# Reordering the ramp, the loop and the last batch of a gated cross-attention kernel

## The chip, the cores and the metric

The kernel runs on one core of a Trainium2 chip. The metric is device microseconds of one execution, input loads and output stores included; lower is better. PE is the matmul engine, DVE the vector engine, ACT the scalar engine, POOL the GpSimd engine, and SP the engine that issues all DMAs here.

## The reference

Eight batches of 512 queries attend to 64 keys each (keys and values are the same projection), then pass a small quantised feed-forward layer. Both blocks are residual and gated by a tanh.

```python
def attend(q, k, v, mask, Wq, bq, Wo, bo):          # 16 heads of 16
    qh, kh, vh = (split_heads(t @ Wq.T + bq) for t in (q, k, v))
    scores = einsum('bhqd,bhkd->bhqk', qh, kh) / sqrt(16)
    p = softmax(where(mask == 0, -1e9, scores))
    return merge_heads(einsum('bhqk,bhkd->bhqd', p, vh)) @ Wo.T + bo

x = x + tanh(g_xattn) * attend(layernorm(x), ctx, ctx, mask, Wq, bq, Wo, bo)
x = x + tanh(g_ffn) * (fp8(layernorm(x).bf16 / s_in) @ fp8(W / s_k) * s_in * s_k + bias)
```

x is 8 x 512 x 256 in float32, ctx 8 x 64 x 256.

## The kernel before

Each engine has its own instruction stream, written out by hand as a list of calls; the streams meet only in semaphores. Every engine works strictly in the order of its list, so a wait holds up everything behind it on the same engine. B is 8 batches, TILES the 4 tiles of 128 queries, HALVES the 2 halves of the 256 features.

For a batch f the steps are these. first_stats (DVE) takes mean and variance, first_deviation (POOL) the inverse deviation, first_norm (ACT) writes z. z_transpose (PE) turns one half of z into a PSUM bank, front_ps; zt_copy (ACT) evicts it; q_project (PE) projects one half of the queries into the same bank, q_float (DVE) adds the bias and evicts it, and q_high (ACT) rounds a copy. scores_by_query(f, t) (PE) makes the scores of tile t, and row_max (DVE) takes the maximum over the keys; two PSUM buffers, score[0] and score[1], alternate. split_max (DVE), negmax_transpose (PE) and shift_copy (ACT) bring the maxima into the layout by key. scores_by_key(c, m) (PE) makes the scores again with keys as rows, the maximum subtracted; exp (ACT, four calls) writes the probabilities; weigh_values(c, m) (PE) makes values and denominators; weighed_copy (ACT) evicts them. The denominators then go through DMAs: move_denominators, reciprocals (DVE), store_reciprocals, spread_reciprocals; attend (POOL) multiplies. out_project (PE) and residual (DVE) end the attention. second_stats (DVE), second_deviation (POOL), second_norm (ACT), u_transpose (PE), u_quantise (ACT), ffn (PE), y_scale (ACT), add_bias and output (DVE) make the feed-forward part, all of it through the one bank rear_ps; store (SP) writes a batch out.

The loop runs i from 0 to B - 2 and is a software pipeline: iteration i holds the softmax of batch c = i, the scores of f = i + 1, the front of g = i + 2 and h = i + 3, out_project of r = i - 1, and the feed-forward part of t = i - 2. Ahead of it stands a ramp for batch 0, 1 and 2; behind it the last batch, whose denominators are transposed on PE (last_den_transpose, last_rden_transpose) and not moved by DMA. prepare_scales and prepare_ffn (DVE) quantise the feed-forward weights once. SP issues the loads at the start in the order of its list. Where an instruction group carries a line, L917 is q_project, L942 and L948 are scores_by_query, L969 to L974 scores_by_key, L955 negmax_transpose, L909 z_transpose, L986 weigh_values, L1028 out_project, L1064 last_out_project, L460 first_norm, L468 second_norm, L535 shift_copy, L751 residual, L762 output, L804 last_output, L405 add_output_bias, L679 to L693 prepare_ffn.

## Time and profile before

| | |
|---|---|
| median of 3 runs | 226.33 us (225.02 to 227.1) |
| the profiled execution, its own time | 227.24 us |
| its span, first to last instruction | 225.4 us |
| PE busy | 170.8 us, 76% |
| DVE busy | 128.5 us, 57% |
| ACT busy | 130.2 us, 58% |
| POOL busy | 90.0 us, 40% |
| mean granted TensorE clock | 0.931 |

Times in rows are microseconds from the start of the span. The profiled execution took 227.24 us by its own count, 1.84 us more than its span, and 0.91 us more than the median. An engine's busy share is an average over three unlike stretches: the ramp to about 36 us, seven iterations of the loop to 176 us, and the last batch.

### The profile page before, as it was taken

What the parts mean: (1) busy time and instruction counts of PE and PEld (TensorE: products, weight loads), DVE (VectorE), ACT (ScalarE), POOL (GpSimd) and SP (SyncE); (2) the same over time, 40 slices, a digit from 0 to 9 for tenths busy, and PEclk for the clock granted to TensorE, in tenths of its full rate; (3) what the DMA queues carried; (4) which work ended last, traced back from release to release, by engine and by line L of the source; (5) the groups of instructions that cost most, each with busy time, mean ns of one, the idle gap of its engine ahead of it and who ended that gap; (6) DMA issues with size and microseconds to landing.
All of it is one profiled execution on the core that took longest, in us unless ns stands there. A gap on an engine that the chain in (4) does not pass through costs nothing. (4 is left out here: it accounts for less than half of the span.)

```text
span 225.4 us, 3529 instructions
## 1 busy us (share of the span) xinstructions
PE 170.8 (76%) x1156; PEld 85.5 (38%) x1156; DVE 128.5 (57%) x275; ACT 130.2 (58%) x225; POOL 90.0 (40%) x110
## 2 busy tenths in 40 slices
PE   0586555986978999997997999799968546784851
PEld 0242411342345345524642563365245211253630
DVE  2043789466278727965693697269456700147564
ACT  2332704676775599479937974973695335332352
POOL 0628133470537369067508633490344114004110
PEclk9999975899999999999999999999999958799785
DMA  6989700001241140135016211601340151002005
GB/s 202 264 219 356 177 0 0 4 3 28 59 116 26 28 145 4 34 100 158 13 39 163 85 29 29 186 6 29 91 124 14 34 149 51 0 0 94 0 0 186
DMA packets 17649, 18.28 MB, mean 81 GB/s; under 512 B 4192, under 2 KB 13664, under 8 KB 17632
## 3 DMA queue, kind: packets, MB, share of 16 engines
q1 hardware_dynamic: 17632, 18.07, 28.5%
q8 instruction: 9, 0.15, 0.3%
q14 instruction: 8, 0.07, 0.1%
HBM read 11.57 MB, written 4.42 MB: 71 GB/s over the span
## 5 line engine op out<-in xcount | busy, mean ns | idle before, releaser
L718 DVE TENSOR_REDUCE negmax<-score 128x16 f32<-128x1024 f32 x32 | 38.4, 1222 | 40.8 <-PE score L948 40.8
L485 ACT ACTIVATE probs<-score 128x1024 f32<-128x1024 f32 x32 | 31.0, 1015 | 21.1 <-PE score L974 21.1
L375 POOL TENSOR_SCALAR vare<-mv 128x4 f32<-128x4 f32 x15 | 3.8, 255 | 85.2 <-DVE mv L815 57.7
L917 PE MATMUL front_ps<-zT,wq 128*128 128x512 f32 x64 | 33.1, 641 | 1.6 <-DVE qf L713 0.9
L1028 PE MATMUL rear_ps<-wo,att 128*128 128x256 f32 x112 | 27.2, 386 | 4.8 <-POOL att L395 1.8
L395 POOL TENSOR_TENSOR att<-rden_wide,pv 128x512 f32<-128x512 f32 x14 | 17.5, 1273 | 20.6 <-DMA rden_wide<-rden_scratch 20.6
L1028 PEld LDWEIGHTS rear_ps<-wo,att 128*128 128x128 f32 x112 | 20.5, 190 | 12.4 <-issue 8.2
L460 ACT ACTIVATE z<-x_all,minus_mean,rstd 128x256 f32<-128x256 f32 x32 | 16.5, 594 | 12.2 <-POOL minus_mean L381 12.2
L468 ACT ACTIVATE u<-x_all,minus_mean,rstd 128x256 bf16<-128x256 f32 x28 | 14.5, 588 | 9.9 <-POOL minus_mean L381 9.8
L480 ACT ACTIVATE q_hi<-qf 128x512 fp32r<-128x512 f32 x16 | 10.0, 624 | 17.3 <-DVE qf L713 17.3
L971 PE MATMUL score<-qf,k_pairs 32*128 32x512 f32 x128 | 19.4, 676 | 0.0
L405 POOL TENSOR_TENSOR x_all<-x_all,bo_tg 128x1024 f32<-128x1024 f32 x8 | 19.1, 2384 | 0.0
L948 PE MATMUL score<-k_hi,q_hi 64*128 64x256 f32 x128 | 18.0, 370 | 0.0
L371 POOL TENSOR_SCALAR mbias<-mask_ti 128x512 bf16<-128x512 int32 x8 | 15.6, 1946 | 5.0 <-PE score L974 3.7
L917 PEld LDWEIGHTS front_ps<-zT,wq 128*128 128x128 f32 x64 | 11.3, 197 | 15.9 <-issue 15.0
L942 PE MATMUL score<-cb,mbias 64*128 64x512 bf16 x64 | 12.5, 385 | 6.0 <-ACT probs L485 5.6
L713 DVE TENSOR_SCALAR qf<-front_ps,bq 128x512 f32<-128x512 f32 x16 | 11.8, 739 | 8.6 <-PE front_ps L917 8.6
L377 POOL TENSOR_TENSOR rstd<-vare,minus_half 128x4 f32<-128x4 f32 x15 | 15.9, 1060 | 1.3
L986 PE MATMUL pv_ps<-probs,v_ones 64*32 64x512 f32 x112 | 15.2, 600 | 0.3 <-ACT weighed L514 0.3
L986 PE MATMUL den_ps<-probs,v_ones 64*32 64x512 f32 x112 | 15.2, 601 | 0.0
L756 DVE TENSOR_TENSOR yb<-y,bias_b 128x512 bf16<-128x512 bf16 x14 | 5.2, 397 | 17.2 <-ACT y L540 17.2
L751 DVE SCALAR_TENSOR_TENSOR x_all<-rear_ps,tgate,x_all 128x512 f32<-128x512 f32 x14 | 10.5, 749 | 7.6 <-PE rear_ps L1028 7.5
(103 smaller groups left out, 289.4 us busy)
## 6 DMA issues: line engine op xcount, KB each, us to landing
rden_wide<-rden_scratch SPq DMA_DIRECT2D x14, 256.0 KB
out_dram<-x_all SPq DMA_DIRECT2D x7, 512.0 KB, 5.9
x_all<-in_x_dram SPq DMA_DIRECT2D x1, 2560.0 KB, 15.4
mask_ti<-in_mask_t_dram SPq DMA_DIRECT2D x16, 128.0 KB, 5.3
pv<-weighed SPq DMA_DIRECT2D x56, 32.0 KB, 2.0
x_all<-in_x_dram SPq DMA_DIRECT2D x3, 512.0 KB, 7.0
ctxT<-in_ctx_t_dram SPq DMA_DIRECT2D x1, 512.0 KB, 6.3
out_dram<-x_all SPq DMA_DIRECT2D x2, 256.0 KB, 2.1
```

The lines of the kernel that those rows point to most:

```text
L371: pool.tensor_scalar(mbias[p][:], mask_ti[p][:], 0.0, MASKED, ALU.is_equal, ALU.mult).then_inc(mt_ready, 1)
L377: pool.tensor_tensor(result[:], first[:], minus_half[:], ALU.pow).then_inc(result_done, 1)
L395: pool.tensor_tensor(att[:, m], rden_wide[:, m], pv[r % 2][:, m], ALU.mult).then_inc(att_ready, 1)
L405: pool.tensor_tensor(x_all[:, f], x_all[:, f], bo_tg[:].unsqueeze(1).broadcast_to((P, TILES, D)), ALU.add).then_inc(xres_ready, 1)
L460: ins = nc.scalar.activation(z[:, n], x_all[:, e, n], ACT.Identity, bias=minus_mean[:, n:n + 1], scale=rstd[:, n:n + 1])
L485: nc.scalar.activation(probs[:, 2 * g:2 * g + 2], score[g % 2][:, :].rearrange("p (a s) -> p a s", a=2), ACT.Exp, scale=float(DK) ** -0.5) ...
L718: nc.vector.tensor_reduce(negmax[:, n], score[n % 2][:, :].rearrange("p (h j) -> p h j", h=H), AX_X, ALU.max, negate=True).then_inc(max_do ...
L917: ins = mm(front_ps[:, :], wq[:, k, m * P:(m + 1) * P], zT[:, k], start=(k == 0), stop=(k == HALVES - 1))
L948: ins = mm(dst, q_hi[rows, m, q_cols], k_hi[p][rows, m].rearrange("p i j -> p (i j)"), start=False, stop=(m == 1))
L971: mm(dst[j], k_pairs[p][pairs[j], m].rearrange("p h j -> p (h j)"), qf[p][pairs[j], m], start=False, stop=False)
L986: ins = mm((pv_ps, den_ps)[q][32 * j:32 * j + 32, :], v_ones[c % 2][rows, pair], probs[rows, pair], start=True, stop=True)
L1028: ins = mm(dst, att[:, m, t * P:(t + 1) * P], wo[:, m], start=(m == 0), stop=(m == HALVES - 1))
```

## The change

The work is nearly the same; its order and its PSUM banks are not.

- **Ramp.** x of batch 0 is loaded in two halves, the keys of batch 0 apart from the rest, and the loads are put in another order: mask 0 ahead of the second constants, x of batches 1 and 2 earlier, wo behind them. The keys of batch 0 are projected alone (project_first_keys), those of the other seven later between the score tiles (project_rest_of_keys, evicted by ACT in rest_of_keys). The first z is made by DVE tile by tile (first_z, from mean and inverse deviation) and transposed tile by tile into two banks; ACT and DVE evict one each. The two query projections of batch 0 go to two banks of their own, and ACT rounds q straight from PSUM (first_q_high). first_norm(2), which makes the z of batch 2, moves from ahead of shift_copy(0) to behind the first two exp calls. prepare_scales and prepare_ffn move into iteration 0, behind reciprocals(0), with buffers of their own.
- **Loop.** PE: u_transpose goes ahead of the first score tile, weigh_values(c, 1) ahead of the third, the fourth ahead of ffn(t, 1). ACT: u_quantise behind the first two weighed copies, both second weighed copies ahead of y_scale. DVE: q_float(f, 1) ahead of first_stats, reciprocals ahead of residual(r, 0), residual(r, 1) and second_stats(r, 1) ahead of output. POOL: second_deviation ahead of add_output_bias. SP stores the reciprocals in two DMAs, not four.
- **Last batch.** Each half has its own banks for values, denominators and their transposes; batch 6 gets other banks for its out_project, u_transpose and ffn; DVE evicts the denominators. The order on PE, ACT and DVE is new.

```diff
@@ SP
-            load_x(0, x_loaded[0])
+            for h in range(2):
+                sp.dma_start(x_all[:, 0, 2 * h:2 * h + 2],
...
+            sp.dma_start(ctxT[:, :, 0:KEYS], keys_by_k[:, :, 0:KEYS]).then_inc(ctx0_loaded, 16)
             sp.dma_start(wq[:], wq_t.rearrange("(k p) n -> p k n", p=P)).then_inc(wq_loaded, 16)
-            sp.dma_start(ctxT[:], ctx_t.rearrange("(k p) n -> p k n", p=P)).then_inc(ctx_loaded, 16)
             sp.dma_start(cf[:], const_f32).then_inc(c_loaded, 16)
             sp.dma_start(bq[:], bq_col).then_inc(c_loaded, 16)
+            load_mask(0)
             sp.dma_start(cb[:], const_b16).then_inc(c_loaded, 16)
-            load_mask(0)
+            load_x(1, x_loaded[1])
+            sp.dma_start(ctxT[:, :, KEYS:], keys_by_k[:, :, KEYS:]).then_inc(ctx_loaded, 16)
...
-            sp.wait_ge(z_ready, 1)
             load_x(2, x_loaded[2])
+            sp.dma_start(wo[:], wo_t.rearrange("(k p) n -> p k n", p=P)).then_inc(w_loaded, 16)
@@ POOL
             for i in range(B):
-                add_output_bias(i)
                 if has(t):
                     second_deviation(t)
+                add_output_bias(i)
@@ ACT
+            def first_q_high(m):
+                act.wait_ge(q_done, m + 1)
+                act.wait_ge(c_loaded, 16 * C_LOADS)
+                nc.scalar.activation(q_hi[:, m], first_q[m][:, :], ACT.Identity, bias=bq[:, m:m + 1]).then_inc(qhi_ready, 1)
+            def rest_of_keys(m):
+                act.wait_ge(kt_done, m + 1)
+                for a in range(2):
+                    ins = nc.scalar.activation(kT[:, m, 1:B, a], rest_keys[m], ACT.Identity, bias=bq[:, m:m + 1])
+                ins.then_inc(kv_ready, 1)
...
+                weighed_copy(c, 0, 0)
+                weighed_copy(c, 0, 1)
                 if has(t):
                     u_quantise(t)
-                weighed_copy(c, 0, 0)
-                weighed_copy(c, 0, 1)
                 if has(g):
                     zt_copy(g, 0)
+                weighed_copy(c, 1, 0)
+                weighed_copy(c, 1, 1)
                 if has(t):
                     y_scale(t, 0)
-                weighed_copy(c, 1, 0)
...
@@ DVE
+            def first_z():
+                dve.wait_ge(rstd_done, 1)
+                for n in range(TILES):
+                    nc.vector.tensor_scalar(z[:, n], x_all[:, 0, n], mv[:, n, 0:1], rstd[:, n:n + 1], ALU.subtract,
+                                            ALU.mult).then_inc(z0_ready, 1)
...
+            def last_den_copy(m):
+                dve.wait_ge(last_pv_done, 2 * m + 2)
+                nc.vector.tensor_copy(den[m][:], last_den[m]).then_inc(last_den_copied, 1)
...
             first_stats(2)
-            prepare_scales()
             q_float(1, 0)
-            prepare_ffn()
             for i in range(B - 1):
+                q_float(f, 1)
                 if has(h):
                     first_stats(h)
-                q_float(f, 1)
...
                 split_max(f)
+                reciprocals(c)
+                if i == 0:
+                    prepare_scales()
+                    prepare_ffn()
                 if has(r):
                     residual(r, 0)
                     second_stats(r, 0)
-                reciprocals(c)
...
                 if has(g):
                     q_float(g, 0)
+                if has(r):
+                    residual(r, 1)
+                    second_stats(r, 1)
                 if has(t):
                     output(t, 0)
                     output(t, 1)
-                if has(r):
-                    residual(r, 1)
-                    second_stats(r, 1)
@@ PE
+                if has(t):
+                    u_transpose(t)
                 scores_by_query(f, 0)
-                if has(t):
-                    u_transpose(t)
                 if has(g):
                     z_transpose(g, 0)
                 scores_by_query(f, 1)
+                weigh_values(c, 1)
                 scores_by_query(f, 2)
                 if has(t):
                     ffn(t, 0)
-                weigh_values(c, 1)
                 if has(g):
                     z_transpose(g, 1)
+                scores_by_query(f, 3)
                 if has(t):
                     ffn(t, 1)
-                scores_by_query(f, 3)
```

**The order in three places.** First, ACT at the end of the ramp. z is the normalised input (the four-tile groups are first_norm), shift the transposed maxima that scores_by_key(0, 0) needs, probs the first exp. Before:

```order
L460 ACTIVATE z<-x_all,minus_mean,rstd 128x256 x4
L565 ACTIVATE v_ones<-front_ps 64x8x16 x2
L503 ACTIVATE k_pairs<-kT,cf 128x2x64 x2
L475 ACTIVATE zT<-front_ps 128x512 x2
L460 ACTIVATE z<-x_all,minus_mean,rstd 128x256 x4
L535 ACTIVATE shift<-score 128x512
L480 ACTIVATE q_hi<-qf 128x512
L485 ACTIVATE probs<-score 128x1024 x2
```

The same place after the change, from the first values on:

```order
L596 ACTIVATE v_ones<-front_ps 64x8x16 x2
L538 ACTIVATE k_pairs<-kT,cf 128x2x64 x2
L486 ACTIVATE z<-x_all,minus_mean,rstd 128x256 x4
L522 ACTIVATE kT<-rear_ps,bq 128x7x64 x2
L501 ACTIVATE zT<-front_ps 128x512
L522 ACTIVATE kT<-den_ps,bq 128x7x64 x2
L501 ACTIVATE zT<-front_ps 128x512
L566 ACTIVATE shift<-score 128x512
L587 ACTIVATE tgate<-gate 128x2
L511 ACTIVATE q_hi<-qf 128x512
L516 ACTIVATE probs<-score 128x1024 x2
L486 ACTIVATE z<-x_all,minus_mean,rstd 128x256 x4
```

The z of batch 2 stood ahead of the shift; now it stands behind the first probs.

Second, DVE at the end of iteration 0. negmax_b is the last step of split_max, rden_rows the reciprocals, qf the query projections of batch 2. Before:

```order
L729 TENSOR_TENSOR negmax_b<-negmax,negmax_b 128x16x16
L736 RECIPROCAL rden_rows<-den_rows 128x64
L713 TENSOR_SCALAR qf<-front_ps,bq 128x512
L701 BN_STATS stats<-x_all 128x6 x4
L706 BN_AGGR mv<-stats 128x2 x4
L713 TENSOR_SCALAR qf<-front_ps,bq 128x512
```

After the change, behind rden_rows and the eight small instructions of prepare_scales (sc):

```order
L715 TENSOR_SCALAR sc<-sc 128x1
L719 TENSOR_SCALAR wf_f<-wf,sc 128x512
L721 TENSOR_SCALAR wf_c<-wf_f 128x512
L722 TENSOR_SCALAR wf_8h<-wf_f 128x512
L724 CAST wf<-wf_c 128x512
L725 TENSOR_SCALAR wf_f<-wf_8h 128x512
L727 TENSOR_SCALAR wf_c<-wf_8h 128x512
L729 SCALAR_TENSOR_TENSOR wf_e<-wf_c,wf_f 128x512
L733 TENSOR_TENSOR wf_q<-wf,wf_e 128x512
L755 TENSOR_SCALAR qf<-front_ps,bq 128x512 x2
```

The weights' preparation now stands between the maxima of batch 1 and the query projections of batch 2.

Third, PE at the start of the last batch (score with mbias, qf and shift is scores_by_key; u in rear_ps is u_transpose; last_v_blk and cf are values and denominators). Before:

```order
L969 MATMUL score<-mbias,cb 128x512 x4
L971 MATMUL score<-qf,k_pairs 128x512 x4
L974 MATMUL score<-shift,cb 128x512 x4
L1036 MATMUL rear_ps<-cb,u 128x128 x8
L1001 MATMUL pv_ps<-probs,last_v_blk 32x512 x2
L1007 MATMUL den_ps<-probs,cf 32x512 x2
L969 MATMUL score<-mbias,cb 128x512 x4
```

After:

```order
L1041 MATMUL score<-mbias,cb 128x512 x4
L1043 MATMUL score<-qf,k_pairs 128x512 x4
L1046 MATMUL score<-shift,cb 128x512 x4
L1041 MATMUL score<-mbias,cb 128x512 x4
L1043 MATMUL score<-qf,k_pairs 128x512 x4
L1046 MATMUL score<-shift,cb 128x512 x4
L1073 MATMUL pv_ps<-probs,last_v_blk 32x512 x2
L1077 MATMUL den_ps<-probs,cf 32x512 x2
```

The transposes of u no longer stand between the two halves of the scores.

## Rows read from the trace of the kernel before

**Rows 1.** The page: granted TensorE clock in 40 slices, and two groups of instructions.

```profile
PEclk9999975899999999999999999999999958799785
...
L718 DVE TENSOR_REDUCE negmax<-score 128x16 f32<-128x1024 f32 x32 | 38.4, 1222 | 40.8 <-PE score L948 40.8
L485 ACT ACTIVATE probs<-score 128x1024 f32<-128x1024 f32 x32 | 31.0, 1015 | 21.1 <-PE score L974 21.1
```

**Rows 2.** What PE waited for, whole span: total, times, longest.

```profile
PE score L942 <- ACT probs L485: 5.6, 5, 1.4
PE rear_ps L1036 <- ACT u L468: 5.4, 1, 5.4
```

**Rows 3.** Timeline of the ramp: start, duration, engine, line; in brackets idle and releaser.

```profile
6.64 1.04 POOL L377 TENSOR_TENSOR rstd<-vare,minus_half 128x4 f32<-128x4 f32 x1
...
15.41 0.60 ACT L475 ACTIVATE zT<-front_ps 128x512 f32<-128x512 f32 x1 [1.95 <-PE front_ps L909]
...
16.06 1.98 PE L917 MATMUL front_ps<-zT,wq 128*128 128x512 f32 x4 [0.69 <-ACT zT L475]
...
22.45 0.39 PE L942 MATMUL score<-cb,mbias 64*128 64x512 bf16 x2 [0.16 <-ACT q_hi L480]
...
29.65 0.40 PE L955 MATMUL score<-cb,negmax_b 128*128 128x128 bf16 x4 [2.11 <-DVE negmax_b L729]
...
33.45 2.07 ACT L460 ACTIVATE z<-x_all,minus_mean,rstd 128x256 f32<-128x256 f32 x4 [5.83 <-POOL minus_mean L381]
...
36.15 1.04 PE L969 MATMUL score<-mbias,cb 64*128 64x512 bf16 x4 [3.21 <-ACT shift L535]
```

**Rows 4.** Timeline of the weights' preparation on DVE, and POOL beside it.

```profile
33.38 2.35 POOL L405 TENSOR_TENSOR x_all<-x_all,bo_tg 128x1024 f32<-128x1024 f32 x1
...
33.65 2.37 DVE L679 TENSOR_SCALAR att<-wf,sc 128x512 f32<-128x512 bf16 x1
...
38.84 0.69 DVE L693 TENSOR_TENSOR wf_q<-wf,pv 128x512 bf16<-128x512 fp8e4 x1
```

**Rows 5.** Timeline of PE in the second batch.

```profile
56.35 1.98 PE L917 MATMUL front_ps<-zT,wq 128*128 128x512 f32 x4
...
68.60 1.99 PE L1028 MATMUL rear_ps<-wo,att 128*128 128x256 f32 x8 [1.83 <-POOL att L395]
...
74.25 0.60 PE L969 MATMUL score<-mbias,cb 64*128 64x512 bf16 x4
```

**Rows 6.** Timeline of iteration 3 on PE.

```profile
94.20 0.61 PE L969 MATMUL score<-mbias,cb 64*128 64x512 bf16 x4
...
104.09 0.63 PE L909 MATMUL front_ps<-cf,z 128*128 128x128 f32 x4 [0.17 <-ACT v_ones L565]
...
109.28 1.97 PE L1028 MATMUL rear_ps<-wo,att 128*128 128x256 f32 x8 [0.36 <-ACT y L540]
...
114.90 0.60 PE L969 MATMUL score<-mbias,cb 64*128 64x512 bf16 x4
```

**Rows 7.** The same iteration on DVE and ACT.

```profile
93.89 1.41 DVE L762 SCALAR_TENSOR_TENSOR x_all<-yb,tgate,x_all 128x512 f32<-128x512 bf16 x2
95.21 0.75 DVE L751 SCALAR_TENSOR_TENSOR x_all<-rear_ps,tgate,x_all 128x512 f32<-128x512 f32 x1
...
99.10 2.07 ACT L468 ACTIVATE u<-x_all,minus_mean,rstd 128x256 bf16<-128x256 f32 x4 [1.05 <-POOL minus_mean L381]
```

**Rows 8.** Timeline of the last batch.

```profile
176.07 0.60 PE L969 MATMUL score<-mbias,cb 64*128 64x512 bf16 x4
...
186.22 1.04 PE L969 MATMUL score<-mbias,cb 64*128 64x512 bf16 x4
...
187.00 2.50 POOL L395 TENSOR_TENSOR att<-rden_wide,pv 128x512 f32<-128x512 f32 x2 [5.77 <-DMA rden_wide<-rden_scratch]
...
207.21 5.41 PE L1064 MATMUL score<-wo,qf 128*128 128x256 f32 x16 [3.09 <-DVE qf L768]
...
222.08 0.75 DVE L804 SCALAR_TENSOR_TENSOR x_all<-last_yb,tgate,x_all 128x512 f32<-128x512 bf16 x1
```

333 lines of the change are left out of this document (190 added, 143 removed).

## The prediction

> **What bounds the kernel now.** I read the clock line of the page first, then the list of what PE waited for, then the timeline stretch by stretch. The loop is PE's: in it the clock is full [rows 1] and PE stops only for single waits. The ends are not. In the ramp and in the last batch the clock slices fall to about half [rows 1], because PE waits there for chains that run through the other engines. The list names them: PE waited 5.4 us once for u (second_norm) and 5.6 us in five waits for exp [rows 2], and 3.21 us once for the shift [rows 3]. So three stretches are worked out apart: ramp with the first two batches, loop, last batch. I follow one number, the lead: how much earlier than before the same PE instruction starts.
>
> **Ramp, to the scores of batch 0.** Before, the inverse deviation is ready at 7.68 (6.64 + 1.04) but the first query projection starts at 16.06 [rows 3]; between them stand the whole key projection, a normalisation by ACT, and two transposes that share one bank with their evictions. After the change DVE writes z by tiles, each transposed as it comes. The nearest row for a tile is half of a 128x512 step of 0.69 [rows 4], 0.35; with its release I take 0.4 (0.25 to 0.5), so z ends at 7.7 + 4 x 0.4 = 9.3. The transposes end about 0.5 later, or about 1.2 after the constants land, whichever is last: the constants stand ahead of less data than before, and I take 10.1. One eviction on each engine, 0.60 [rows 3], gives the first projection at 10.9. It takes 1.98 with its eviction's release [rows 3]; the second goes to another bank at once, so both end at 14.8. One rounding of 0.6 and the first score tile starts at 15.5, against 22.45 [rows 3]: lead 6.9.
>
> From there four row maxima of 1.22 [rows 1] bound the way, and half the rest of the keys, about 1.7 (a projection's 1.98 over 448 of 512 columns), goes between tiles: maxima out by 23.0, against 29.65 for negmax_transpose [rows 3], lead 6.7. Then the real gain of the ramp. Before, the shift stands on ACT behind first_norm(2), which starts only at 33.45 after 5.83 us of waiting for POOL, and scores_by_key(0, 0) starts at 36.15 [rows 3]. After, what is late next is on ACT the two evictions of z of batch 1 (0.6 each), the keys' copies between them (about 1.1) and the projection of 1.98: last eviction 23.8, projection 23.9 to 25.8. scores_by_key(0, 0) at 25.8: **lead 10.4**. Bounds: 8 if the loads or the constants land 2.4 us later than I assume (no row shows the new order of loads), 11 if the tiles cost 0.25.
>
> A price can be named here. Beside first_z, POOL may begin mask_bias(0). Before, one DVE instruction of the weights took 2.37 us, and ended 0.3 us after POOL's addition, which ran from 33.38 to 35.73 [rows 4]. If a tile of first_z meets mask_bias(0) so, it waits up to 2 us; I charge 0.6. The Trainium skill, SBUF — State Buffer, section Who interferes with whom, states that a pair of ports is held by DVE or GpSimd for a whole instruction while the other blocks. By that rule alone the ramp would give 2 us less; the row agrees that such a wait exists.
>
> **First two batches.** q_float(2, 0) now waits for the weights. Before, that block ran from 33.65 to 39.53 [rows 4], 5.9 us with the 2.37 in it; without POOL beside it I put the first instruction at 0.4 and the block at 3.9. POOL has nothing to do at that time: its addition for batch 1 ends about 39.4. After: split_max(1) ends about 40.5, since the scores no longer meet a half clock; then 1.7 for reciprocals and prepare_scales, 3.9 for the block, 0.75 for q_float: PE's second projection of batch 2 starts at 47.0 against 56.35 [rows 5], lead 9.35, after standing idle for 2.65 us behind scores_by_key(1, 0). So the block that was hidden costs 2.65 us here, and 4.65 if it takes 5.9. Half of that comes back: before, out_project(0, 0) started at 68.60 after 1.83 us of waiting for attend [rows 5], which hung on a DMA; the reciprocals now leave earlier and are stored by half the DMAs, and attend is held by POOL's own queue instead. I get out_project at 57.95 and scores_by_key(2, 0) at 63.75 against 74.25 [rows 5]: **lead 10.5**. PE's idle time may bring the clock down for a while; half speed for 4 us would cost 2, I charge 1.0.
>
> **Loop, iterations 2 to 6.** Iteration 3 stands for them: 94.20 to 114.90, 20.70 us [rows 6]. Its waits begin on DVE. residual(r, 1) starts at 95.21 because the two outputs stand ahead of it (93.89, 1.41 us); second_norm starts at 99.10, 3.89 later, ACT having idled 1.05 [rows 7]; two exps and the values follow, and z_transpose(g, 0) starts at 104.09 [rows 6]. With residual(r, 1) ahead of the outputs it starts when its projection is done, 0.13 after the iteration's start, and second_norm at 0.13 + 3.89 = 4.0 against 4.9: z_transpose moves from 9.89 to 8.96. Then something is given back. From z_transpose to out_project PE took 5.19, of which 0.36 was a wait [rows 6], so 4.83 of work, and that work stays. But the fourth score tile now comes ahead of ffn(t, 1), so that nothing lies between that ffn and out_project, which waits for y_scale(t, 1), an eviction: 4.83 + 0.75 = 5.58. Net 0.93 - 0.39 = 0.54, and the rest of the iteration, 5.62 from out_project on [rows 6], stays: 20.16. Iterations 3 to 6 took 81.87 together (94.20 to 176.07 [rows 6, 8]); I put three at 20.16 and the last, which has no z to transpose, at 18.75: 2.6 less. Iteration 2 took 19.95 (74.25 to 94.20 [rows 5, 6]) and so loses 0.2. **Lead 12.9** at the last batch. On POOL, second_deviation ahead of add_output_bias puts the 2.4 us of the addition [rows 4] ahead of mask_bias and attend; attend then ends 12.8 after the iteration's start, out_project needs it at 14.5: hidden, with 1.7 to spare. SP's two stores fewer shorten a queue that nobody waits for now.
>
> **Last batch.** Before: 176.07 to the end of the span, 49.3 us, with the second half of the scores at 10.15 (186.22), the last projection at 31.1 (207.21) and the last DVE step ending at 46.8 (222.83) [rows 8]; 2.6 more for the store. After, from the same start: the first scores take 1.9 and two exps 1.9, the second half starts at 4.0 instead of 10.15, since u no longer stands ahead of it. second_norm holds ACT from 4.0 to 6.0 (2.07 [rows 7]), exps 3 and 4 end at 8.0 (1.015 each [rows 1]). The longest chain then: last values 8.7, transposes of the denominators 9.3, reciprocals and DVE's second eviction 10.5, its transposes 11.1, reciprocal transposes 11.7, ffn(5, 1) 12.3, out_project(6, 0) 1.8, reciprocal transposes 0.6, out_project(6, 1) 1.8: the last projection starts at 16.4 against 31.1. Behind it the gain shrinks: DVE has residuals, statistics and four outputs in a row, and PE's small steps wait for ACT. I add from there 16.8 to the last DVE step (before 15.6), as DVE's queue is longer now: 33.2. PE stands idle for some 2.8 us ahead of u_transpose(6), and the clock will likely be at half behind that, as at the end before [rows 1]: 1.8 more, since the small transposes and ffn steps on the chain go from 0.6 to 1.05. With the store 37.6: **gain 11.7**, between 8 (another 4 us of PE at half speed) and 13.5.
>
> **The sum.** Span 225.4 - 12.9 - 11.7 + 0.6 (POOL beside first_z) + 1.0 (clock) = 202.4; with the 1.84 around it 204.2 for the profiled execution; the median lay 0.91 lower: **203.3 us**.
>
> **Rivals.** First, the clock: PE's waits in the ramp bring it down as before. The first matmuls of scores_by_key took 1.04 there and 0.60 at full clock [rows 3, 5], so PE's 4.7 us of work between 24 and 30 takes 3.4 more, and the last batch pays 2 more: 208.7. For it: the dip at the same work before [rows 1]. Against it: after the change PE has no wait of over 1 us there. The Trainium skill, TensorE: Matmul & The Clock Gate, section Part 1: The HAM clock gate (the "warmup" mystery), says the clock follows how busy PE has lately been; by it this rival holds if the ramp's small waits add up.
>
> Second, the weights' block costs its 5.9, the idle time grows to 4.65 and the clock falls behind it, 2 us each: 207.3. Against it: POOL is idle then.
>
> Third, the last batch doesn't do what its new order says: another chain (residual, statistics, deviation, norm of batch 6, which hangs on attend's DMA) ends as late as before, and its 49.3 us stay: 203.3 + 11.7 = 215.0. Against it: attend ran at 187.00 before [rows 8], 10.9 into the batch, and its DMAs now start earlier.
>
> Fourth, slower than before: POOL becomes the bound of the loop. Its chain is two deviations of about 2 (1.04 of it the power [rows 3]), the addition 2.35 [rows 4], a mask of 2 and attend 2.5 [rows 8], 10.8 in all; if each large step waits out a DVE instruction as in [rows 4], up to doubling them, out_project comes 7 us later than now in each of five iterations, a period of 27.2: 203.3 + 5 x 7.0 = 238. It decides once the chain passes 12.5 us, and the whole gain is gone at about 17.5. Against it: DVE's steps beside it read PSUM for the most part, and one such meeting shows in the trace.
>
> **How the numbers follow.** My forecast 0.58 (199.5 to 207), clock 0.17, block 0.14, last batch 0.07, POOL 0.04. The range 199.5 to 209.5 holds nearly all of the first three: 0.8. A measurement of this kernel tells about 1% from no change. Faster by over 1%: all but POOL and some unforeseen, 0.93; within 1% 0.03; slower 0.04.
>
> **What would show it.** scores_by_key(0, 0) near 25.8; PE idle 2 to 3 us ahead of q_project(2, 1); an iteration of about 20.2 with second_norm right behind the second exp and a wait for y ahead of out_project; the last batch's projection some 16 to 17 us after its start. I am wrong if the first score tile starts after 18, if the loop's period isn't below 20.7, or if the last batch takes over 42.

## The result, and the profile after

| | before | predicted | after |
|---|---|---|---|
| median | 226.72 us (225.02 to 231.05, 4 runs) | 203.3 us (199.5 to 209.5) | 211.24 us (210.15 to 212.59, 4 runs) |
| span of the profiled execution | 225.4 us | 202.4 us | 210.3 us |
| mean granted clock | 0.931 | | 0.948 |

The ratio is 0.9343 (95% interval 0.9244 to 0.9443): faster, as forecast, but by less. Ratios, here and below, leave out executions over 1.5% above the fastest of their kernel, a slower state that the kernels fall into now and then; here that is the 231.05 of before, without which its median is 226.33 and the gain 15.1 us, where 23.0 was forecast. In the same milestones as the prediction (starts of PE instructions in the trace; the last column is how much later than forecast):

| | before | predicted | after | late |
|---|---|---|---|---|
| first score tile | 22.45 | 15.5 | 17.37 | 1.9 |
| scores_by_key(0, 0) | 36.15 | 25.8 | 27.70 | 1.9 |
| scores_by_key(2, 0) | 74.25 | 63.75 | 68.53 | 4.8 |
| scores_by_key(7, 0) | 176.07 | 163.2 | 172.14 | 9.0 |
| last batch takes | 49.3 | 37.6 | 38.2 | 0.6 |

9.0 and 0.6 less the 1.6 charged for POOL and the clock are the 8 us that are missing: 1.9 in the ramp, 2.9 in the second batch, 4.2 in the loop, 0.6 at the end.

The page of the changed kernel: clock, then POOL's two steps of the deviations (L397 adds epsilon, L399 is the power). It answers to [rows 1]; the clock is now full except in the second batch and at the end.

```profile
PEclk9999999996799999999999999999999999999555
...
L397 POOL TENSOR_SCALAR vare<-mv 128x4 f32<-128x4 f32 x15 | 5.5, 368 | 87.5 <-DVE mv L860 65.3
...
L399 POOL TENSOR_TENSOR rstd<-vare,minus_half 128x4 f32<-128x4 f32 x15 | 17.3, 1154 | 1.3
```

What PE waited for, as [rows 2] (total, times, longest). The 5.4 us for u are 3.0 now, and the 5.6 for exp ahead of scores_by_query are 3.0; but those for exp ahead of scores_by_key grew from 1.2 to 3.3. The five waits for y ahead of out_project grew from 1.8 us in sum (the first line, from before) to 4.3, 0.87 in each of five iterations; one of 3.1 for qf is new.

```profile
PE rear_ps L1028 <- ACT y L540: 1.8, 5, 0.4
...
PE rear_ps L1103 <- ACT y L571: 4.3, 5, 0.9
PE front_ps L977 <- ACT v_ones L596: 4.2, 6, 0.7
PE score L1041 <- ACT probs L516: 3.3, 7, 2.1
PE front_ps L986 <- DVE qf L755: 3.1, 1, 3.1
PE front_ps L1111 <- ACT u L494: 3.0, 1, 3.0
PE score L1012 <- ACT probs L516: 3.0, 5, 0.7
```

The ramp on PE, as [rows 3]: a transpose of z, the two first query projections, first score tile, negmax_transpose(0), scores_by_key(0, 0).

```profile
9.01 0.42 PE L966 MATMUL rear_ps<-cf,z 128*128 128x128 f32 x1
...
11.49 3.38 PE L986 MATMUL pv_ps<-zT,wq 128*128 128x512 f32 x4 [0.78 <-DVE zT L697]
14.71 1.88 PE L986 MATMUL den_ps<-zT,wq 128*128 128x512 f32 x4
...
17.37 0.39 PE L1012 MATMUL score<-cb,mbias 64*128 64x512 bf16 x2 [0.56 <-ACT q_hi L506]
...
25.09 0.40 PE L1025 MATMUL score<-cb,negmax_b 128*128 128x128 bf16 x4
...
27.70 0.61 PE L1041 MATMUL score<-mbias,cb 64*128 64x512 bf16 x4
```

Two like projections take 3.38 and 1.88, and the eight transposes ahead of them start 0.21 us apart: PE starts at about half its rate (runs 4 and 9 test this). The clock column doesn't say so; this is the stretch of the first one by engines (after the length: PE, PEld, DVE, ACT, POOL, then the granted clock).

```profile
11.40:14.70 3.30, 3.21 (x4) 1.43 (x5) 1.73 (x9) 0.00 (x0) 1.29 (x3) 1.00 0.46 115
```

The weights' block on DVE (the reciprocals ahead of it, its first and last instruction, then q_float(2, 0)), as [rows 4], and PE behind it, as [rows 5]; then the stretch from 50 us on, with the clock at 0.50.

```profile
43.33 0.55 DVE L778 RECIPROCAL rden_rows<-den_rows 128x64 f32<-128x64 f32 x1 [0.83 <-DMA den_rows<-weighed]
...
44.88 0.48 DVE L719 TENSOR_SCALAR wf_f<-wf,sc 128x512 f32<-128x512 bf16 x1
...
48.17 0.69 DVE L733 TENSOR_TENSOR wf_q<-wf,wf_e 128x512 bf16<-128x512 fp8e4 x1
48.78 0.74 DVE L755 TENSOR_SCALAR qf<-front_ps,bq 128x512 f32<-128x512 f32 x1
...
49.67 3.75 PE L986 MATMUL front_ps<-zT,wq 128*128 128x512 f32 x4 [3.12 <-DVE qf L755]
...
50.00:52.00 2.00, 2.00 (x3) 0.81 (x3) 0.00 (x0) 2.00 (x3) 0.00 (x0) 0.50 0.70 215
```

Iteration 3, 88.86 to 109.94, as [rows 6, 7]: the outputs on DVE, POOL's second_deviation beside them, second_norm on ACT, and two of PE's waits.

```profile
90.70 1.38 DVE L807 SCALAR_TENSOR_TENSOR x_all<-yb,tgate,x_all 128x512 f32<-128x512 bf16 x2
...
90.87 0.63 POOL L397 TENSOR_SCALAR vare<-mv 128x4 f32<-128x4 f32 x1 [8.38 <-DVE mv L860]
91.59 1.39 POOL L399 TENSOR_TENSOR rstd<-vare,minus_half 128x4 f32<-128x4 f32 x1
...
96.00 0.23 POOL L397 TENSOR_SCALAR vare<-mv 128x4 f32<-128x4 f32 x1
96.31 1.04 POOL L399 TENSOR_TENSOR rstd<-vare,minus_half 128x4 f32<-128x4 f32 x1
...
93.61 2.08 ACT L494 ACTIVATE u<-x_all,minus_mean,rstd 128x256 bf16<-128x256 f32 x4 [0.90 <-POOL minus_mean L403]
...
98.61 0.63 PE L977 MATMUL front_ps<-cf,z 128*128 128x128 f32 x4 [0.72 <-ACT v_ones L596]
...
104.32 1.97 PE L1103 MATMUL rear_ps<-wo,att 128*128 128x256 f32 x8 [0.87 <-ACT y L571]
...
109.94 0.60 PE L1041 MATMUL score<-mbias,cb 64*128 64x512 bf16 x4
```

The period is 21.08 us in iterations 3 to 5 (20.70, 21.10 and 20.58 before), 20.33 in iteration 2 and 20.04 in iteration 6. The same two steps of POOL take 0.63 and 1.39 beside the outputs, and 0.23 and 1.04 in first_deviation 5 us later.

The last batch on PE, as [rows 8]: halves of the scores, out_project(6, 0), last projection, u_transpose(6); and the last DVE step.

```profile
176.14 0.61 PE L1041 MATMUL score<-mbias,cb 64*128 64x512 bf16 x4 [2.11 <-ACT probs L516]
...
185.50 1.89 PE L1103 MATMUL front_ps<-wo,att 128*128 128x256 f32 x8
...
189.40 3.62 PE L1142 MATMUL score<-wo,qf 128*128 128x256 f32 x16
...
196.05 1.03 PE L1111 MATMUL front_ps<-cb,u 128*128 128x128 bf16 x8 [3.03 <-ACT u L494]
...
207.00 0.75 DVE L849 SCALAR_TENSOR_TENSOR x_all<-last_yb,tgate,x_all 128x512 f32<-128x512 bf16 x1
```

### The profile page after: what moved, and what is told of

It reads as the page before. It is cut to its first block and busy times, and to the rows that moved or that the text cites. A ratio compares the mean times of both kernels' runs of the same rounds, so it can differ in the third digit from the quotient of the medians.

```text
span 210.3 us, 3561 instructions
## 1 busy us (share of the span) xinstructions
PE 166.8 (79%) x1168; PEld 87.5 (42%) x1168; DVE 128.6 (61%) x282; ACT 127.5 (61%) x222; POOL 93.8 (45%) x110
## 5 line engine op out<-in xcount | busy, mean ns | idle before, releaser
L397 POOL TENSOR_SCALAR vare<-mv 128x4 f32<-128x4 f32 x15 | 5.5, 368 | 87.5 <-DVE mv L860 65.3
L986 PE MATMUL front_ps<-zT,wq 128*128 128x512 f32 x56 | 29.3, 647 | 3.4 <-DVE qf L755 3.1
L1103 PE MATMUL rear_ps<-wo,att 128*128 128x256 f32 x96 | 23.2, 385 | 5.1 <-ACT y L571 4.3
L1103 PEld LDWEIGHTS rear_ps<-wo,att 128*128 128x128 f32 x96 | 17.7, 190 | 11.0 <-issue 8.8
L511 ACT ACTIVATE q_hi<-qf 128x512 fp32r<-128x512 f32 x14 | 8.7, 624 | 18.3 <-DVE qf L755 18.3
L755 DVE TENSOR_SCALAR qf<-front_ps,bq 128x512 f32<-128x512 f32 x14 | 10.5, 748 | 12.5 <-PE front_ps L986 12.5
L399 POOL TENSOR_TENSOR rstd<-vare,minus_half 128x4 f32<-128x4 f32 x15 | 17.3, 1154 | 1.3
L501 ACT ACTIVATE zT<-front_ps 128x512 f32<-128x512 f32 x15 | 9.0, 600 | 10.5 <-PE front_ps L966 8.5
L486 ACT ACTIVATE z<-x_all,minus_mean,rstd 128x256 f32<-128x256 f32 x28 | 14.4, 588 | 0.0
L796 DVE SCALAR_TENSOR_TENSOR x_all<-rear_ps,tgate,x_all 128x512 f32<-128x512 f32 x12 | 8.9, 742 | 8.5 <-PE rear_ps L1103 8.5
```

The costliest lines, as they stand in the source:

```text
L399: pool.tensor_tensor(result[:], first[:], minus_half[:], ALU.pow).then_inc(result_done, 1)
L986: ins = mm(dst[:, :], wq[:, k, m * P:(m + 1) * P], zT[:, k], start=(k == 0), stop=(k == HALVES - 1))
L1103: ins = mm(dst, att[:, m, t * P:(t + 1) * P], wo[:, m], start=(m == 0), stop=(m == HALVES - 1))
```

## Experiments

My theory: three losses, each apart from the others. POOL's second_deviation collides with the outputs (loop), PE starts at half rate (ramp), and the weights' block costs a wait and then the clock (second batch). The rivals stand with each run. All are edits of the changed kernel. The kernel before ran again beside each group of runs, with medians from 226.23 to 227.59 us, so 1 us between the medians of two runs shows little by itself; the readings rest on stretches of the traces, one traced execution for each run.

**1. The outputs moved.**

```diff
                     first_stats(h)
+                if has(t - 1):
+                    output(t - 1, 0)
+                    output(t - 1, 1)
                 row_max(f, 0)
...
-                if has(t):
-                    output(t, 0)
-                    output(t, 1)
...
             r, t = B - 2, B - 3
+            output(t - 1, 0)
+            output(t - 1, 1)
```

> The changed kernel with one edit on VectorE: output(t, 0) and output(t, 1) leave the end of an iteration, where they run beside second_deviation on GpSimd, and stand in the next iteration behind first_stats, where VectorE waits 2.75 us for a score tile. Theory 1 (the two outputs, which read two operands from SBUF, slow GpSimd's small steps beside them): vare and rstd fall from 0.63 and 1.39 us back to 0.23 and 1.04 us in iterations 2 to 6, second_norm on ScalarE starts 0.75 us earlier and its wait falls from 0.90 to about 0.15 us; TensorE's waits for probs (0.67) and v_ones (0.72) shrink by as much, the period falls from 21.08 to 20.35 us, and with five such iterations the time is about 207.5 us (206.5 to 208.5). Rival (GpSimd's steps are long there for a reason of their own, for instance that mv2 has only just been written): 0.63 and 1.39 us stay, the period stays 21.1 us, and the time is 210.5 to 212 us. Second rival (GpSimd is faster, but ScalarE's lead is eaten by y_scale, for which out_project already waits 0.87 us): that wait grows to about 1.5 us and the time is within 1 us of 211.

Measured: 209.11 us, ratio to before 0.9201 (0.915 to 0.9253). The period is 20.34 us in every one of iterations 2 to 5. POOL and ACT in iteration 4 of this run; the third and fourth POOL rows are first_deviation, which now has the outputs beside it (113.30 to 114.68).

```profile
109.07 0.23 POOL L397 TENSOR_SCALAR vare<-mv 128x4 f32<-128x4 f32 x1 [7.61 <-DVE mv L860]
109.39 1.04 POOL L399 TENSOR_TENSOR rstd<-vare,minus_half 128x4 f32<-128x4 f32 x1
...
113.47 0.64 POOL L397 TENSOR_SCALAR vare<-mv 128x4 f32<-128x4 f32 x1
114.18 1.39 POOL L399 TENSOR_TENSOR rstd<-vare,minus_half 128x4 f32<-128x4 f32 x1
...
111.07 2.08 ACT L494 ACTIVATE u<-x_all,minus_mean,rstd 128x256 bf16<-128x256 f32 x4 [0.16 <-POOL minus_mean L403]
```

The stretching went with the outputs, to a place where nobody waits. PE's waits at the score tile behind u_transpose are gone; those for v_ones and y stay. For the steps and the period theory 1 holds, and both rivals fall. The time missed its range: the gain of 0.74 us comes in four iterations (3 to 6), 2.96 in sum, and not in five. The other changes of the span (210.3 to 206.6) lie where this edit does nothing: 2.1 us less from scores_by_key(0, 0) to scores_by_key(2, 0) (see run 11), and 1.4 more in the last batch, where the granted clock was 0.79 from 172 to 180 us.

**2. ffn(t, 1) ahead of the fourth score tile.**

```diff
-                scores_by_query(f, 3)
                 if has(t):
                     ffn(t, 1)
+                scores_by_query(f, 3)
```

> The changed kernel with one edit on TensorE: ffn(t, 1) stands ahead of scores_by_query(f, 3) again, as in the kernel before. Theory 1 (the swap in the change is what makes out_project(r, 0) wait 0.87 us for y_scale(t, 1) instead of 0.36): ffn(t, 1) issues when y_scale(t, 0) ends, at about +13.8 us of the iteration, y_scale(t, 1) ends about 0.35 us earlier, the wait at out_project(r, 0) falls from 0.87 to about 0.2 us while 0.3 us of wait appear ahead of ffn(t, 1); the period falls from 21.08 to about 20.7 us and the time by 5 x 0.35 = 1.8 us, to about 209.5 us. Rival (the last score tile comes 0.6 us later, and with it the last row_max, split_max and negmax_transpose): out_project is earlier but negmax_transpose waits, the period stays near 21.1 us and the time within 1 us of 211.

Measured: 210.39 us (0.9268, 0.9197 to 0.9338); the period 20.96 instead of 21.08, where 20.7 was expected. The wait of 0.87 became one of 0.34 ahead of ffn(t, 1) and one of 0.32 ahead of out_project. The mechanism is there, but it is worth 0.12 us an iteration and not 0.35, and the times (209.44 to 212.07) can't be told from those of the changed kernel.

**3. q_float(2, 0) ahead of the weights' block.**

```diff
                 if i == 0:
                     prepare_scales()
+                    q_float(g, 0)
                     prepare_ffn()
...
-                if has(g):
+                if i > 0 and has(g):
                     q_float(g, 0)
```

> The changed kernel with one edit on VectorE in iteration 0: q_float(2, 0) stands between prepare_scales and prepare_ffn, so the weights' block of 3.98 us comes behind it. Theory 1 (the block ahead of q_float costs twice: TensorE's 3.12 us of waiting for qf, and then its fall to a granted clock of 0.50, at which the next projection takes 3.75 instead of 1.98 us): q_project(2, 1) starts at 46.5 instead of 49.67 us, the clock stays 1.00 from 48 to 56 us, scores_by_key(2, 0) starts at about 63.8 to 64.5 instead of 68.53 us, and the time falls by 4 to 5 us, to about 206.5 us. Rival 1 (the wait moves behind the block: q_float(2, 1) and the copy q_high(2, 1), which stands ahead of the exponentials of the second half on ScalarE, come only at 50.4 us): TensorE idles 1 to 2 us at weigh_values(1, 0) instead, and the gain is about 2.5 us. Rival 2 (the idle is the cost and the clock falls anyway): q_project(2, 1) early, but a granted clock of 0.50 in part of 46 to 56 us, and a gain near 3 us.

Measured: 209.79 us (0.925, 0.9173 to 0.9327). In the profiled execution (span 205.5) scores_by_key(2, 0) starts at 63.86, as expected, and the clock is 1.00 from 40 to 64 us. From scores_by_key(1, 0) on it takes 19.50 us instead of 23.87. What is late next is attend: out_project(0, 0) waits 1.46 us for it.

```profile
58.21 1.99 PE L1104 MATMUL rear_ps<-wo,att 128*128 128x256 f32 x8 [1.46 <-POOL att L420]
```

The other executions lie 1.5 to 3.4 us higher in span, and the median gained 1.5 us where 4 to 5 were expected; run 11 shows one reason.

**4. Warming matmuls at the start.**

```diff
+            pe.wait_ge(warm_ready, 1)
+            for _ in range(11):
+                mm(score[0][:, 0:S], warm[:, 0:P], warm[:], start=True, stop=True)
             project_first_keys()
```

> The changed kernel with eleven matmuls (128x512 bf16, of a tile of zeros) ahead of project_first_keys, from about 1.5 us on, into a bank that the first score tile overwrites; nothing else differs and the output is the same. Theory 1 (the ramp missed its forecast because TensorE, no longer busy with the projection of all keys, meets the first query projection at half its rate: 3.38 instead of 1.9 us, and the eight transposes before it 0.21 us apart): with TensorE busy from 1.5 us, project_first_keys takes about 1.0 instead of 1.97 us, the transposes end about 1 us after they start at 8.74, the first projection takes 1.9 us, and the first score tile comes about 2 us earlier (15.4 instead of 17.37 us); the time falls by about 2 us, to 209.2 us. Rival (the 3.38 us are not the clock but the operands: wq or zT are read while 220 to 280 GB/s of loads land in the same memory): the durations stay 3.38 and 0.42 us, and the time stays within 1 us of 211.

Measured: 210.63 us (0.919, 0.91 to 0.928), from 207.95 to 212.44. Profiled: project_first_keys 1.10 us (1.97 in the changed kernel), the transposes 0.11 us apart, the first projection 1.98 us, the first score tile at 14.41. The operands are not the cause: loads landed beside this projection as well (161 GB/s from 10 to 12 us, against 115 in the stretch above). But the time is uneven, and the median within 1 us of 211 decides nothing; see runs 6 and 9.

**5. The old loop in the changed kernel.** The loops of all four engines as before the change (the loop part of the diff above, reversed; its lines for POOL and the end of PE's).

```diff
+                add_output_bias(i)
                 if has(t):
                     second_deviation(t)
-                add_output_bias(i)
...
-                scores_by_query(f, 3)
                 if has(t):
                     ffn(t, 1)
+                scores_by_query(f, 3)
```

> The changed kernel (its ramp, its weights' block, its last batch) with the loop of the kernel before on all four engines; in iteration 0 alone q_float(1, 1) stays ahead of first_stats(3). Theory 1 (the new order of the iteration loses time: its period is 21.08 us where the old one had 20.58 to 21.10): from scores_by_key(2, 0) to scores_by_key(7, 0) it takes 101.8 us as in the kernel before, instead of 103.6, and the time is about 209.4 us (208.5 to 210.5). Rival 1 (the old loop was shorter only because it came into each iteration in another state, and the new ramp and the block bring it into the same one): about 103.6 us again, and a time within 1 us of 211. Rival 2 (the new order gains elsewhere, in the first two iterations or at the entry to the last batch): the time is over 212 us.

Its four executions took 209.12 to 213.34 us at mean clocks from 0.955 down to 0.935, so its time decides nothing. In the trace the clock is full through the loop, and the five iterations take 101.86 us, as in the kernel before (101.82), against 103.61 in the changed one. So the new order as such loses 1.75 us; with the outputs moved it takes 100.65 and wins 1.2.

**6. The four edits together.**

> All four edits together: outputs in the next iteration, ffn(t, 1) ahead of scores_by_query(f, 3), q_float(2, 0) ahead of the weights' block, and the eleven warming matmuls. Theory 1 (the four losses are apart from each other in time, so their gains add up): scores_by_key(0, 0) at 24.75 us as with the warming alone, scores_by_key(2, 0) 36.5 us later at 61.2 us, five periods that sum to 100.1 us, the last batch 38.5 us, in sum a span of 199.8 and a time of 201.7 us (200.5 to 203). Rival (they hide each other: what one wait gives back the next one takes, as at attend on GpSimd, for which out_project(0, 0) waited 1.46 us once the block was out of the way): only the largest shows, 207 to 208 us.

Measured: 206.13 us (0.9058, 0.8986 to 0.9129). The five periods sum to 100.1 us and the last batch takes 38.2, as expected. The 4.4 us above the expectation lie ahead of that, at scores_by_key(0, 0) (27.72 instead of 24.75) and from there to scores_by_key(2, 0) (38.1 us instead of 36.5): in the profiled execution the warming did not hold. Behind a wait of 0.73 us for the constants the granted clock fell, and a later fall ahead of q_project(2, 0) made that one 3.41 us. Stretches of this run, and its first projection:

```profile
8.20:9.70 1.50, 1.50 (x8) 1.28 (x8) 0.51 (x2) 0.00 (x0) 1.50 (x1) 0.56 0.97 271
...
10.66 3.78 PE L992 MATMUL pv_ps<-zT,wq 128*128 128x512 f32 x4 [0.78 <-DVE zT L699]
```

**7. Copies in the place of the outputs.** As run 1, and beside second_deviation four copies of 128x512 f32 that nothing reads (iterations 2 to 5):

```diff
+                if has(t) and f < B - 1:
+                    for dst in (wf_c, wf_e, *(d[:].rearrange('p (k d) -> p k d', k=HALVES) for d in den)):
+                        nc.vector.tensor_copy(dst, wf_f)
```

> The outputs stand in the next iteration, as in the first experiment, and in their old place, beside second_deviation on GpSimd, VectorE makes four copies of 128x512 f32 from SBUF to SBUF (wf_f into scratch that nothing reads; iterations 2 to 5): one SBUF operand each, about 0.43 us each as in the weights' block. Theory A (only an instruction with two operands in SBUF holds up GpSimd's small steps): vare and rstd of second_deviation stay at 0.23 and 1.04 us, the period stays at 20.3 us and the time near 209. Theory B (a fast copy with one operand does it as well): vare rises to between 0.4 and 0.7 us, or rstd to 1.4 us, and the period to about 21 us, the time to about 211.

Measured: 209.29 us in one run; the period is 20.77. Iteration 4 (the copies run from 109.51 to 110.91):

```profile
109.68 0.60 POOL L397 TENSOR_SCALAR vare<-mv 128x4 f32<-128x4 f32 x1 [7.71 <-DVE mv L860]
110.36 1.11 POOL L399 TENSOR_TENSOR rstd<-vare,minus_half 128x4 f32<-128x4 f32 x1
...
111.83 0.24 POOL L403 TENSOR_SCALAR minus_mean<-minus_mean 128x4 f32<-128x4 f32 x1
```

Theory B: a copy with one operand holds POOL up too. Here it is vare that pays (0.37 us); rstd, beside the last copies, is only 0.07 longer. POOL's last step, which releases second_norm, starts 4.16 us into the iteration instead of 3.74, and the period is longer than in run 1 by about the same, 0.43. The one time stays near the 209 of theory A.

**8. The four edits, and PE kept busy in the last batch.** Run 6, and:

```diff
             scores_by_key(B - 1, 0)
+            pe.wait_ge(x1_ready, 2 * (B - 2))
+            for _ in range(8):
+                mm(rear_ps[:, :], warm[:, 0:P], warm[:], start=True, stop=True)
             scores_by_key(B - 1, 1)
...
             last_out_project(1)
+            pe.wait_ge(y_ready, 2 * (B - 2))
+            for _ in range(12):
+                mm(rear_ps[:, :], warm[:, 0:P], warm[:], start=True, stop=True)
             u_transpose(r)
```

> The four edits together, and in the last batch two more rows of idle matmuls of zeros into the bank rear_ps: eight between the halves of scores_by_key(7) and twelve ahead of u_transpose(6), where TensorE waits 2.11 and 3.04 us and then works at a granted clock of 0.50 (until 175.4 us, and from about 192 us to the end). Theory 1 (the clock falls because TensorE stands still there): the clock stays 1.00 in both places, the second half of the scores and weigh_values take 1.5 us less, u_transpose(6), ffn(6) and the last projections about 1.5 us less in sum on the chain that ends last, and the time is about 2.5 us below that of the four edits alone, near 199.3 us. Rival (ScalarE and VectorE bound the end, not TensorE, or the clock falls in a later wait anyway): the gain is under 1 us.

Measured: 201.77 us (0.8898, 0.8837 to 0.8959), span 199.1. The last batch takes 36.5 us instead of 38.2, so of the 4.4 us below run 6 1.7 is the end's part (2.5 were expected); the rest is mostly a ramp that stayed at full rate in this execution (scores_by_key(0, 0) at 24.90 and not 27.72). The clock still fell at 40 to 44 us (0.58) and from about 190 us on.

**9. The ramp alone, its waits filled.** Run 4, and:

```diff
             project_first_keys()
+            for _ in range(3):
+                mm(score[0][:, 0:S], warm[:, 0:P], warm[:], start=True, stop=True)
             first_z_transpose()
+            for _ in range(3):
+                mm(score[0][:, 0:S], warm[:, 0:P], warm[:], start=True, stop=True)
             q_project(0, 0)
```

> The changed kernel with the eleven warming matmuls, three more behind project_first_keys and three ahead of q_project(0, 0), and nothing else. The eleven alone held the clock in one profiled execution (first projection 1.98 us, first score tile at 14.41 us), but with the other edits it fell to 0.56 at 8.2 us behind a wait of 0.73 us (3.78 us, 17.38 us). Theory 1 (the clock falls in that wait unless TensorE is busy in it): the first projection takes 1.98 us, the first score tile comes at 14.5 to 14.8 us, 2.6 to 2.9 us before the changed kernel's 17.37, and the time is 2.5 us lower in every execution, 208.7 us. Rival (it is left to chance, whatever TensorE does): 3.4 to 3.8 us for the first projection again, and executions that differ by 3 us.

Measured: 208.49 us (0.925, 0.9196 to 0.9303), from 207.73 to 209.86. The ramp of the profiled execution; the loads came later than in run 4, so the score tile starts at 15.15:

```profile
9.06 0.27 PE L969 MATMUL front_ps<-cf,z 128*128 128x128 f32 x1
...
10.67 1.98 PE L989 MATMUL pv_ps<-zT,wq 128*128 128x512 f32 x4
...
15.15 0.39 PE L1015 MATMUL score<-cb,mbias 64*128 64x512 bf16 x2 [0.56 <-ACT q_hi L508]
```

The projection takes 1.98 us, as theory 1 has it. That an unfilled wait must bring the fall is not shown: in run 8 the wait for the constants was 0.75 us and unfilled, and the first projection took 1.98 there too.

**10. All these waits filled.** Run 8 is "the run before" of the text below, and the matmuls stand as in run 9 and here (k is 5 ahead of ffn(6, 0) and 3 ahead of each last_ffn_project):

```diff
+                if i < 2:
+                    pe.wait_ge(kv_ready, 2)
+                    for _ in range((9, 6)[i]):
+                        mm(rear_ps[:, :], warm[:, 0:P], warm[:], start=True, stop=True)
                 if has(r):
                     out_project(r, 0)
...
             u_transpose(r)
+            for _ in range(k):
+                mm(rear_ps[:, :], warm[:, 0:P], warm[:], start=True, stop=True)
             ffn(r, 0)
```

> The four edits with TensorE kept busy in the last batch, as in the run before, and with idle matmuls of zeros in the other waits in which the clock fell in some execution: three behind project_first_keys, three ahead of q_project(0, 0), nine ahead of negmax_transpose(1), where TensorE waits 2.11 us and the next projection then took 3.09 us, six ahead of out_project(0, 0), five ahead of ffn(6, 0), and three ahead of each last_ffn_project. Theory 1 (each of those waits costs the clock, in some executions or in all): granted clock 1.00 in all stretches, q_project(2, 0) 1.95 us, scores_by_key(1, 0) 1.3 us earlier than 43.01, the last projections 0.6 us each, a time of about 199.5 us, and the executions within 1 us of each other. Rival (the added matmuls stand ahead of work that has become ready, so they delay as much as they give): 201 to 203 us.

Measured: 199.63 us (0.8849, 0.8805 to 0.8892), four executions from 199.12 to 201.03, clock 0.991 to 0.998. The last batch takes 36.0 us. The page's clock:

```profile
PEclk9999999999999999999999999999999999999998
```

This is the fastest version, 11.6 us below the changed kernel; the executions lie within 1.9 us, where 1 was expected. In the traced one, the slowest of the four, the start was slow all the same, with the column at 1.00: project_first_keys took 1.97 us, and the first score tile comes at 16.36.

**11. Matmuls of zeros behind the weights' block alone.**

```diff
                 scores_by_key(c, 0)
+                if i == 1:
+                    for _ in range(14):
+                        mm(rear_ps[:, :], warm[:, 0:P], warm[:], start=True, stop=True)
                 q_project(f, 1)
```

> The changed kernel with one edit: fourteen matmuls of zeros (128x512 bf16, into rear_ps) between scores_by_key(1, 0) and q_project(2, 1), where TensorE waits 3.12 us for qf behind the weights' block. The wait itself stays. Theory 1 (the block costs twice, the wait and the clock that falls in it): q_project(2, 1) starts at about 49.7 us as before, but takes 1.98 instead of 3.75 us, the granted clock is 1.00 from 48 to 56 us, scores_by_key(2, 0) starts 1.9 us earlier, at about 66.6 us, and the executions of the changed kernel, which fell into two groups with spans of 210.3 to 210.7 at a mean clock of 0.948 and of 208.3 at 0.965, all lie in the faster group: about 210.2 us. Rival 1 (the wait alone is the cost, the slow stretch belongs to something else): no change, 211 us in two groups. Rival 2 (the clock falls at the next wait instead): the fall moves to 58 us or later and the time stays at 211.

Measured: 211.19 us (0.9371, 0.9311 to 0.9431). In its place the theory holds: the projection takes 1.95 us, and from scores_by_key(1, 0) to scores_by_key(2, 0) it is 21.86 us instead of 23.87. But the time did not fall, as rival 2 had it: in the profiled execution the clock fell later, in iteration 6, which took 21.61 instead of 20.04 us. The projection, then iteration 6:

```profile
49.03 1.95 PE L989 MATMUL front_ps<-zT,wq 128*128 128x512 f32 x4
...
158.00:162.00 4.00, 2.87 (x30) 0.93 (x30) 2.36 (x2) 3.07 (x6) 0.94 (x1) 0.81 0.02 3
162.00:166.00 4.00, 3.13 (x23) 1.76 (x20) 2.62 (x3) 2.38 (x4) 0.00 (x0) 0.77 0.07 14
```

Why the clock falls there in this execution and not in the changed kernel's stays open; the waits are the same (0.68 and 0.28 us for exp).

The fall behind the block is not fixed by the order either. In the traces of runs 1, 4, 7 and 9, which leave this place as the changed kernel has it, the clock fell one wait earlier, behind the 2.11 us ahead of negmax_transpose(1). q_project(2, 0) then took 2.95 to 3.41 us instead of 1.94, but PE waited only 1.38 to 1.58 us for qf, and the next projection ran at the full clock. The two projections in run 1:

```profile
42.95 3.25 PE L988 MATMUL front_ps<-zT,wq 128*128 128x512 f32 x4
...
49.54 1.96 PE L988 MATMUL front_ps<-zT,wq 128*128 128x512 f32 x4 [1.52 <-DVE qf L755]
```

From scores_by_key(0, 0) to scores_by_key(2, 0) these four take 38.64 to 38.87 us, as run 11 does (38.81), against 40.83 in the changed kernel: a fall ahead of the block hides in the wait for it. By them the edit of run 3 (36.46) is worth 2.2 to 2.4 us, and not 4.4.

**12. The clock alone.** The changed kernel's order, with the matmuls of zeros of runs 10 and 11.

> The changed kernel in its own order (outputs, ffn(t, 1) and q_float(2, 0) where the change has them), and TensorE kept busy by matmuls of zeros in all the waits of the tenth experiment and in the wait of 3.1 us behind the weights' block. It separates what the clock costs from what the order costs. Theory 1 (the two add up): scores_by_key(0, 0) at about 25 us, scores_by_key(2, 0) 38.9 us later at 63.9, the five periods 103.6 us as in the changed kernel, the last batch 36.0 us as in the tenth experiment, a span of 203.5 and a time of 205.3 us (204 to 206.5), at a mean granted clock of 0.99. The order alone is then worth the remaining 5.7 us to the 199.6 of the tenth experiment. Rival (the waits of the old order make the clock fall in places that are not filled, as in iteration 6 of the run with the block alone): 207 us or more, and a mean clock under 0.98.

Measured: 206.65 us (0.9127, 0.9062 to 0.9193), clock 0.987 to 0.996; scores_by_key(0, 0) at 24.88, scores_by_key(2, 0) at 64.32. The time is just above the range expected: the profiled execution lost 1.4 us in iteration 6 again. So of the 11.6 us between the changed kernel and run 10 the clock is about 4.6 and the order of three steps about 7.0 (4.9 and 6.3 by the ratios to before), with such losses to the clock still in the second part.

## Why the prediction was wrong

Three steps failed, in the ramp, the second batch and the loop. In the loop it was the mechanism and not only a size: 2.4 us were to be gained there, and 1.8 were lost. Of the prediction's own signs of being wrong that one came (a period of 21.08, not below 20.7); the other two did not (first score tile 17.37, last batch 38.2).

**Ramp.** z came at 8.14, earlier than the 9.3 of the forecast; mask_bias(0) began at 8.07, as the last tile ended, so the 0.6 charged for POOL was not needed. The transposes ended at 10.7 (10.1); the eight took 1.97 us, and 1.09 in run 4. The step that failed is "It takes 1.98 with its eviction's release [rows 3]": it took 3.38. I read 1.98 in a place where PE had been at work for 8 us, and moved it to PE's start. The trace of before showed the price, in a row that I did not read: the first projection of the keys, and the second.

```profile
8.22 3.75 PE L896 MATMUL score<-ctxT,wq 128*128 128x512 f32 x4 [8.22 <-DMA ctxT<-in_ctx_t_dram]
...
12.62 2.32 PE L896 MATMUL score<-ctxT,wq 128*128 128x512 f32 x4
```

The work that the change removed from the start had paid the slow phase; now the query projection pays it. Runs 4 and 9 give it back (first score tile at 14.41 and 15.15, forecast 15.5). From there on the steps held: negmax_transpose to scores_by_key(0, 0) took 2.61 us (forecast 2.8), with ACT's evictions and the projection late next, as said.

**Second batch.** The block took 3.98 (3.9) and PE waited 3.12 (2.65): nearly right. Of the 2.9 us, 0.8 arose ahead of q_project(2, 1), mostly because the reciprocals waited 0.83 for the denominators' DMA. The step mis-sized is "half speed for 4 us would cost 2, I charge 1.0": it cost 2.0 in the traced execution (run 11), and nothing in the sum of the two batches where the clock fell earlier (runs 1, 4, 7 and 9). What was to come back through attend did: from q_project(2, 1) to out_project(0, 0) PE took 12.97 us, with those 2.0 in it, against 12.25 before; 10.95 was forecast, without them. In run 3, where PE gets there earlier, it waits 1.46 us for attend.

**Loop.** The step that failed is "second_norm at 0.13 + 3.89 = 4.0 against 4.9". residual(r, 1) did start at the forecast place and second_deviation at +2.01, but the 3.89 did not carry over: moving the outputs behind residual(r, 1) put them beside second_deviation, 0.40 and 0.35 us longer, and second_norm came at +4.75. So 0.15 of 0.93 was gained (0.88 by the prediction's own rows, 4.90 less 4.02), while the give-back was there in full (a wait of 0.87, forecast 0.75). With the outputs out of the way (run 1) second_norm starts at +4.01, z_transpose(g, 0) at +9.01 (forecast 8.96), and the period is 20.34 against the 20.16 forecast; that run 6 has 20.19 is no confirmation, as its order is another. The outputs are 2.96 of the 4.2 us. Of the rest 0.55 is iteration 6, put at 18.75 with no row for it: it took 19.30 even in run 1. The prediction had named this kind of meeting twice, for first_z and as the fourth rival, and looked for it at POOL's large steps; it came at two small ones, of four elements per partition. The Trainium skill, SBUF — State Buffer, section Who interferes with whom, says that a VectorE instruction with two SBUF inputs contends with a GpSimd instruction that reads SBUF, and that VectorE in a two-port mode, which a copy can enter, contends with GpSimd too. The changed kernel and run 7 agree, with 0.63 and 0.60 us for a step of 0.23.

**Last batch.** Second half of the scores at +4.0 (4.0), out_project(6, 0) at +13.4 (12.3; 0.8 of it from second_norm, at +4.8 and not 4.0 by the same meeting with the outputs), last projection at +17.3 (16.4), last DVE step ended at +35.6 (35.0), 38.2 in all (37.6). The clock fell behind the wait of 3.03 us, as charged (1.8); with that wait and others filled the last batch is 2.1 us shorter (run 12).

**Rivals.** The clock rival was right in kind and nearly in size (5.4 us; 4.6 by run 12), at other places: the start and the second batch, not the work from 24 to 30 us. The weights' block of 5.9 and the unchanged last batch did not come; POOL was no bound.

## What to carry to other kernels

A duration is worth only as much as the place it was read in: before moving one to where an engine starts or comes out of a wait, look for a row of like work in such a place. When a step is moved out of one engine's way, see which other engine's small steps on the critical chain it now lies beside; VectorE work from SBUF stretches GpSimd's. Where TensorE's waits can't be removed, matmuls of zeros into a free bank kept its clock in the waits that they filled (run 10); in runs 11 and 12 it then fell in one that was not filled. And a cost read in one trace can belong to that execution: look at the same stretch in the traces of other kernels that share it.

## What the runs showed of the hardware

- PE's first work runs at half rate though the clock column prints 1.00: like projections of 3.38 and 1.88 us, transposes 0.21 us apart instead of 0.11 (runs 4 and 9). The Trainium skill, TensorE: Matmul & The Clock Gate, section Part 1: The HAM clock gate (the "warmup" mystery), has TensorE start at 1.2 GHz; the durations agree, the column does not.
- Behind the same wait the granted clock fell in one trace and not in another. The changed kernel and run 1 run alike up to negmax_transpose(1) (42.56 and 42.55 us, behind 2.11 us of waiting); from 42 to 44 us the clock was 1.00 in one and 0.54 in the other. It fell behind 0.73 us of waiting in run 6 and not behind 0.75 in run 8. The four executions of the changed kernel fall in two pairs, spans of 210.3 and 210.7 us at 0.948, and of 208.3 and 208.4 at 0.965; where their clocks differed is not shown, as one is traced. In run 10, with the waits filled, the clock was 0.991 to 0.998.
- VectorE instructions from SBUF lengthened GpSimd steps of four elements per partition: beside the outputs from 0.23 to 0.63 or 0.64 us and from 1.04 to 1.39, beside copies to 0.60 and 1.11 (runs 1 and 7).
